# Turning the attention probabilities as two halves of 64 rows, with one PSUM bank holding the same rows of two tiles

## What was changed

The turns of two tiles are made together. A 128 x 128 transpose becomes two of 64 rows (queries) by 128 keys, one on each row half of the array, with 64 moving columns of the identity. Rows 0 to 63 of all four query tiles go to one bank and rows 64 to 127 to the other, for both tiles, so that a bank holds the same row half of two tiles. ScalarE and VectorE read a bank as before, and write it to the two tiles of `pT` in pieces of 64 elements. The turns of both tiles wait for both banks, and the value product of a tile waits for both halves of its pair of tiles.

```diff
--- before.py
+++ after.py
@@ -357,6 +357,15 @@
     def oT_bank(h):
         return rows_ps if at_the_end(h) else oT_ps
 
+    def pT_halves(part, h, first, half):
+
+        at = (RT * h + first) % RING
+        return part[:, at:at + 2].rearrange("p t (q a r) -> p t q a r", a=2, r=P // 2)[:, :, :, half]
+
+    def pT_banked(h, first, half):
+
+        return pT_bank(h, first + half).rearrange("p (t q r) -> p t q r", t=2, r=P // 2)
...
@@ -731,12 +740,11 @@
-        def pT_first(h, t):
+        def pT_first(h, first, half):
             if h is not None:
 
-                act.wait_ge(pT_done, RT * h + t + 1)
-                i = RT * h + t
-                nc.scalar.activation(pT[HI][:, i % RING], pT_bank(h, t), ACT.Copy).then_inc(pT_hi, 1)
+                act.wait_ge(pT_done, RT * h + first + half + 1)
+                nc.scalar.activation(pT_halves(pT[HI], h, first, half), pT_banked(h, first, half), ACT.Copy).then_inc(pT_hi, 1)
...
@@ -752,9 +760,9 @@
-            pT_first(head, 0)
+            pT_first(head, 0, 0)
             next_exps(1)
-            pT_first(head, 1)
+            pT_first(head, 0, 1)
...
@@ -765,8 +773,8 @@
-            pT_first(head, 2)
-            pT_first(head, 3)
+            pT_first(head, 2, 0)
+            pT_first(head, 2, 1)
...
@@ -923,13 +931,12 @@
-        def pT_rest(h, t):
+        def pT_rest(h, first, half):
             if h is not None:
 
-                dve.wait_ge(pT_hi, RT * h + t + 1)
-                i = RT * h + t
-                nc.vector.tensor_tensor(pT[LO][:, i % RING], pT_bank(h, t), exact(pT[HI][:, i % RING]),
-                                        ALU.subtract).then_inc(pT_lo, 1)
+                dve.wait_ge(pT_hi, RT * h + first + half + 1)
+                nc.vector.tensor_tensor(pT_halves(pT[LO], h, first, half), pT_banked(h, first, half),
+                                        exact(pT_halves(pT[HI], h, first, half)), ALU.subtract).then_inc(pT_lo, 1)
 
         def slot(s, follow):
             head, ahead = head_at(s), head_at(s + 2)
@@ -944,7 +951,7 @@
                     if n == 1 and s - 1 in CARRIED:
-                        pT_rest(head_at(s - 1), RT - 1)
+                        pT_rest(head_at(s - 1), 2, 1)
...
@@ -955,10 +962,10 @@
-            pT_rest(head, 0)
+            pT_rest(head, 0, 0)
-            pT_rest(head, 1)
+            pT_rest(head, 0, 1)
...
@@ -1192,36 +1199,40 @@
                         if n == 2:
                             mm.then_inc(scores_done, 1)
 
-        def transpose(h, t, s):
+        def transposes(h, first, s):
             if h is None:
                 return
-            if t == 0:
+            if first == 0:
 
                 pe.wait_ge(probs_ready, 4 * h + 4 + 2 * (1 - h % 2))
                 if h == 0:
 
                     pe.wait_ge(front_read, through("v", 0, 0))
-            i = RT * h + t
-            if roomy(h) and t >= BANKS:
-
-                place = t - (0 if out is None else BANKS)
-                pe.wait_ge(masked, 4 * (HEADS_ALL - 1) + (1, 3, 2, 4)[place])
+            i = RT * h + first
+            if roomy(h) and first >= BANKS:
+
+                places = [first + half - (0 if out is None else BANKS) for half in range(2)]
+                pe.wait_ge(masked, 4 * (HEADS_ALL - 1) + max((1, 3, 2, 4)[place] for place in places))
                 pe.wait_ge(front_read, bank_read(VALUE_BANK if out is None else KEY_BANK, s))
                 if i >= RING:
 
                     pe.wait_ge(oT_done, (i - RING) // RT)
             if roomy(h - 1):
 
-                pe.wait_ge(pT_lo, i - RT + 1)
-            elif roomy(h) and t >= BANKS:
+                pe.wait_ge(pT_lo, i + 1 - RT + 1)
+            elif roomy(h) and first >= BANKS:
                 pass
             elif i >= BANKS:
 
-                pe.wait_ge(pT_lo, i - BANKS + 1)
-            for q in range(RT):
-                mm = nc.tensor.transpose(pT_bank(h, t)[:, q * P:(q + 1) * P],
-                                         probs[:, h % 4, q, t * P:(t + 1) * P], ident[:])
-            mm.then_inc(pT_done, 1)
+                pe.wait_ge(pT_lo, i + 1 - BANKS + 1)
+            for n in range(2):
+                for q in range(RT):
+                    for half in range(2):
+                        own = slice(half * HEAD, (half + 1) * HEAD)
+                        mm = nc.tensor.transpose(pT_banked(h, first, half)[:, n, q],
+                                                 probs[own, h % 4, q, (first + n) * P:(first + n + 1) * P], ident[own, own])
+                        if n and q == RT - 1:
+                            mm.then_inc(pT_done, 1)
 
         def times_values(h, t):
             if h is None:
@@ -1242,7 +1253,7 @@
 
             for i in (HI, LO):
 
-                pe.wait_ge((pT_hi, pT_lo)[i], RT * h + t + 1)
+                pe.wait_ge((pT_hi, pT_lo)[i], RT * h + t // 2 * 2 + 2)
                 mm = nc.tensor.matmul(oT_bank(h)[:], v_sb[:, h // GROUP % 2, t, h % GROUP], pT[i][:, (RT * h + t) % RING],
                                       start=(t == 0 and i == HI), stop=(t == RT - 1 and i == LO))
             if t == RT - 1:
@@ -1256,8 +1267,7 @@
                 keep_busy(rows_ps, REFILL)
             own_first = before and s - 1 in H_AT
             if own_first:
-                transpose(head, 0, s)
-                transpose(head, 1, s)
+                transposes(head, 0, s)
             if ahead is not None and s not in LATE_SCORES:
                 scores(ahead // 2, ahead % 2, s)
             if s in FILL_AT:
@@ -1282,8 +1291,7 @@
                 first_of_two()
             if s in FILL_AT:
                 keep_busy(rows_ps, 12)
-            transpose(head, 2, s)
-            transpose(head, 3, s)
+            transposes(head, 2, s)
             times_values(last_head, 2)
             times_values(last_head, 3)
             if s in LATE_SCORES:
```

More of the change, by code:

```diff
@@ L980, in slot @@
                 norm_again(norm)
-            pT_rest(head, 2)
+            pT_rest(head, 2, 0)
             if s not in CARRIED:
-                pT_rest(head, 3)
+                pT_rest(head, 2, 1)
             if ahead is not None and late:
```

## The program it belongs to

```python
def _L0_gnn_ref(x, adjacency_mask, Wq, Wk, Wv, Wo, bo):
    ...
    sim = jnp.einsum('bhid,bhjd->bhij', q, k) * scale
    sim = jnp.where(adjacency_mask[:, None, :, :], sim, neg)
    attn = jax.nn.softmax(sim, axis=-1)
    out = jnp.einsum('bhij,bhjd->bhid', attn, v)
    out = out.transpose(0, 2, 1, 3).reshape(x.shape[0], x.shape[1], INNER)
    return out @ Wo + bo
...
h = jnp.maximum(_layernorm(x, axis=-1), 0.0)
x = x + _L0_gnn_ref(h, adj, ...)
```

## Baseline

| what | value |
|---|---|
| time, median of 3 runs | 515.27 us (515.14 to 515.45) |
| span of the profiled execution, slowest core | 512.9 us (cores 512.0 to 512.9) |
| TensorE matmul busy | 480.1 us, 94% |
| TensorE weight loads busy | 389.7 us, 76% |
| VectorE, ScalarE, GpSimd busy | 340.8, 340.1, 275.7 us (66%, 66%, 54%) |
| granted TensorE clock, mean | 0.992 on core 1, 0.992 to 0.998 over the cores |
| granted clock from 115 to 215 us | 1.00 |

### Its profile

The page is one execution under the profiler, slowest core; times in us unless marked ns, Lnnn a source line. Parts: engine busy times, 40 slices in busy tenths (PEclk is TensorE's granted clock), DMA queues, the critical chain, the costliest instruction groups (busy, mean ns, idle before and its releaser), DMA issues. The chain is left out here.

```text
span 512.9 us, 7888 instructions; the slowest of 8 cores (512.0 to 512.9 us)
## 1 busy us (share of the span) xinstructions
PE 480.1 (94%) x2808; PEld 389.7 (76%) x2808; DVE 340.8 (66%) x771; ACT 340.1 (66%) x708; POOL 275.7 (54%) x292
## 2 busy tenths in 40 slices
PE   7979989999889999989999999999999999899985
PEld 6657767767667778768888888888788877677774
DVE  5884798679988875885457455453354465988853
ACT  2798858696799985997364554644435445769972
POOL 2676597554965652567754534426244345555560
PEclk9999989999999999999999999999999999989999
DMA  8201100000000000060140000000000020000011
GB/s 200 47 21 43 41 22 22 1 2 1 0 2 0 2 1 0 3 204 10 35 145 0 1 0 2 0 1 0 1 1 1 0 83 1 8 3 2 2 42 42
DMA packets 12727, 12.70 MB, mean 25 GB/s; under 512 B 1680, under 2 KB 11024, under 8 KB 12688
## 3 DMA queue, kind: packets, MB, share of 16 engines
q1 hardware_dynamic: 12688, 12.20, 8.6%
HBM read 11.14 MB, written 1.05 MB: 24 GB/s over the span
## 5 line engine op out<-in xcount | busy, mean ns | idle before, releaser
L596 POOL TENSOR_SCALAR L_probs<-L_probs,L_row_recip 128x512 f32<-128x512 f32 x128 | 87.2, 696 | 85.5 <-DVE L_row_recip L924 85.4
L724 ACT ACTIVATE L_probs<-L_probs,L_row_shift 128x512 f32<-128x512 f32 x128 | 91.7, 717 | 34.0 <-DVE L_row_shift L915 33.8
L915 DVE CUSTOM_DVE_ANT_0 L_probs<-L_scores_ps,L_mask 128x512 f32<-128x512 f32 x128 | 81.7, 684 | 12.1 <-PE L_scores_ps L1189 11.8
L1920 POOL TENSOR_TENSOR L_a<-L_a_full,L_a 128x512 fp32r<-128x512 f32 x32 | 41.5, 1301 | 85.6 <-ACT L_a_full L1955 85.5
L931 DVE TENSOR_TENSOR L_pT<-L_pT_ps,L_pT 128x512 fp32r<-128x512 f32 x116 | 77.3, 682 | 9.6 <-ACT L_pT L739 9.0
L1222 PE MATMUL L_pT_ps<-ident,L_probs 128*128 128x128 f32 x464 | 67.5, 281 | 10.8 <-DVE L_pT L931 7.5
L1246 PE MATMUL L_oT_ps<-L_pT,L_v_sb 128*128 128x512 f32 x248 | 73.4, 418 | 3.8 <-ACT L_oT_part L708 3.8
L1222 PEld LDWEIGHTS L_pT_ps<-ident,L_probs 128*128 128x128 f32 x464 | 50.8, 141 | 30.0 <-DVE L_pT L931 13.5
L739 ACT ACTIVATE L_pT<-L_pT_ps 128x512 fp32r<-128x512 f32 x116 | 65.3, 595 | 2.9 <-PE L_pT_ps L1222 2.3
L1952 ACT ACTIVATE L_a<-L_a_full 128x512 fp32r<-128x512 f32 x32 | 20.2, 633 | 59.8 <-DVE L_a_full L2027 59.8
L1189 PE MATMUL L_scores_ps<-L_kT,L_qT 64*128 64x512 f32 x384 | 55.2, 418 | 3.3 <-DVE L_row_shift L915 1.4
(11 more groups left out here) (181 smaller groups left out, 875.5 us busy)
## 6 DMA issues: line engine op xcount, KB each, us to landing
L_first_stage<-L_qkv SPq DMA_DIRECT2D x6, 256.0 KB, 4.5
L_later_stage<-L_qkv SPq DMA_DIRECT2D x12, 128.0 KB, 2.4
L_w_stage<-L_W_cols SPq DMA_DIRECT2D x2, 512.0 KB, 5.2
L_attn_stage<-L_attn_t SPq DMA_DIRECT2D x4, 256.0 KB, 4.6
L_mix_stage<-L_A_w_t SPq DMA_DIRECT2D x4, 256.0 KB, 5.4
out<-res SPq DMA_DIRECT2D x4, 256.0 KB, 2.7
res<-x SPq DMA_DIRECT2D x4, 128.0 KB, 2.7
adj_sb<-adj SPq DMA_DIRECT2D x2, 256.0 KB, 6.6
```

Of the source, the lines that this page charges most:

```text
L596: nc.gpsimd.tensor_scalar(part, part, row_recip[:, h % 4, q:q + 1], 1.0, ALU.mult, ALU.mult,).then_inc(probs_ready, 1)
L724: nc.scalar.activation(part, part, ACT.Exp, bias=row_shift[:, h % 4, q:q + 1], scale=-1.0, accum_out=row_sum[:, h % 4, q:q + 1],).then_inc ...
L915: nc.vector.tensor_tensor_reduce(probs[:, h % 4, q], scores_ps[:, 2 * m + a], mask[:, b % BATCHES, q], -SCALE, LEAST, ALU.add, ALU.min, ro ...
L1920: nc.gpsimd.tensor_tensor(a_sb[LO][:, t], a_full[:, t], exact(a_sb[HI][:, t]), ALU.subtract).then_inc(tanh_lo, 1)
```

## On the chip

The kernel now needs 1.2% more time.

The kernel after takes 521.56 us (519.63 to 521.76, 4 runs), beside 515.2 us for the kernel before on the same chip: ratio 1.0116, 95% interval 1.0099 to 1.0133. It is slower by about 6 us. A few executions of some of these kernels took 526 to 570 us, with a lower clock on one of the chip's two dies, and the ratios leave them out. The profiled execution has a span of 520.0 us on its slowest core (core 2).

The account below looks back on a forecast made before the run. TensorE, busy 94% of the span, was taken as what the others mostly wait for. Quicker turns -20, switches +13 and banks +6 sum to about 0, leaning slower: 516.5 us, range 503 to 532.

Parts of the forecast that it names:

- quicker turns: Turns of the probabilities on TensorE: 16 half turns in 8 pairs save 0.31 us for two tiles, 20 us in all.
- The rate of the half turns: Turns on TensorE: a pair of half turns estimated at 0.07 us, against 0.108 us from one full-row turn to the next.
- the 534 us forecast for that case: Turns on TensorE: if a pair takes the 0.11 us of the fp32r loads, nothing is saved; time near 534 us.
- That all of the 20 us would count: TensorE's turns: the 20 us saved entered the sum in full, as TensorE is what the others mostly wait for.
- VectorE and ScalarE could not follow every gain: VectorE and ScalarE, busy 66% each: their work is unchanged, so the sum of about 0 leans to slower.
- The switches: TensorE, between full and half rows: about 0.2 us lost each, two more for each of 32 heads, +13 us.
- The banks: Ahead of the turns: both banks must be read before either is filled; losses in half the heads, +6 us.

## Looking back

### Why the prediction was right on slower, and where one of its terms was off

The forecast was 516.5 us (503 to 532), a little slower, as the sum -20 (quicker turns) + 13 (switches of the array between full and half rows) + 6 (both banks must be free before either is filled). Measured: 521.56 us, ratio 1.0116.

**The main cause.** The change adds two costs, each larger than the 6 us lost, a wait for both banks and switches of the array between full and half rows: with the wait for both banks alone, full-row turns kept, the kernel took 522.18 us against 514.71 (+7.5); with two switches of the array per head alone, it took 522.65 us (+8.0); with both, 531.0 us against 514.93 (+16.1). Turning in halves of 64 rows on top of both gives 1.0116 times the kernel before in place of 1.0314, so it returns only 10.2 us of the 20 that it takes off TensorE.

**The rate of the half turns: right.** The forecast took 0.07 us for a pair of half turns, where a full-row turn took 0.108. The trace after has 0.069 us: 16 half turns in 0.71 us, with 229 ns for one, so (0.71 - 0.23) / 7. If a pair had taken 0.11 us, nothing would have been saved; the 534 us forecast for that case lay outside the range of 503 to 532. TensorE is relieved of (8 x 0.108 - 8 x 0.069) x 64 = 20 us, as forecast. Their weight loads, 16 in 0.58 us with 141 ns for one, follow pair by pair after (0.58 - 0.14) / 7 = 0.063 us. The Trainium skill, "TensorE: Matmul & The Clock Gate", section "LDWEIGHTS (loading the stationary operand)", has a load take its columns / 1.2 in ns, which would be 107 ns for these 128 columns; the estimate from it, even with the two halves side by side, is 0.107 us a pair and no gain. Here the measurement decides against it for these f32 loads. For the fp32r loads of the scores the trace agrees with it: four of 64 rows by 128 columns took 0.30 us, 0.11 us from pair to pair.

**That all of the 20 us would count: the step that failed.** Only 10.2 us did. In one slot of the second layer most of it counts: 8.05 us with full-row turns and both costs, 7.50 us in the kernel after, 0.55 us of the 0.62 that two pairs of tiles save. Such slots are only a part of the whole. Where TensorE waits, the quicker turns lengthen the wait: another slot of the same layer takes 11.11 us in the kernel after (from 135.11 us), with 2.6 us of waits for VectorE, and 10.35 us with full-row turns and both costs, with 1.7 us of them. In the first layer there is the clock besides: from the scores near 30 us to those near 52 us the kernel after takes 22.55 us on its slowest core, with the clock at 0.57 from 38 to 46 us, and the kernel with full-row turns and both costs 21.52 us, with the clock at 0.79 there. Over the span TensorE's waits for VectorE ahead of the turns are 25.8 us against 21.2, and those for ScalarE ahead of the value products 5.8 us against 3.3: 7.1 us more. By the starts of the scores on the slowest cores the quicker turns return 1.5 us of about 5 in the first layer, 6.3 of about 10 in the second and 2.0 of about 5 in the last. The forecast said that VectorE and ScalarE could not follow every gain, and left about 2 us for it (516.5 beside the 514.3 of its sum); what did not arrive was 10 us, half of the gain.

**The switches: the cause right, the size too high.** 13 us were forecast, as 0.2 us for each of 64. One half turn with its two switches, added to each head, put the start of the value product 1.17 us behind that of the turns instead of 0.79: 0.38 us for the two and the half turn, so at most 0.19 each, and about 0.16 if the half turn itself takes 0.07 (an estimate). Of 32 x 0.38 = 12 us 8.0 reached the end. Slots without waits grew by the full 0.4 us (7.06 to 7.45), and slots with waits took it up: one with 2.2 us of waits took 10.76 us without the switches and 10.35 us with them. The Trainium skill, "TensorEngine Tiling (Array Packing)", section "Key Properties", says that changing the tiling mode drains TensorE. The trace agrees: half-row turns overlap the full-row product behind them by 0.07 us, full-row turns did by 0.25.

**The banks: the mechanism right, the size partly luck.** 6 us were forecast, 7.5 measured with full-row turns. The rows given for it (0.56 us of turning where 0.44 was left) make 0.12 us a head, about 2 us for half of the 32 heads; the 6 us were a guess on top, and one slot of the second layer grew by 0.57 us with this wait alone (7.06 to 7.63). The trace shows the mechanism named: the first tile's turns used to start right behind the scores, 1.60 us after these began, and now start after 2.45 us, when VectorE has read the last bank of the head before, a read that it had put off behind a mask. TensorE's wait for VectorE ahead of the turns rose from 7.5 us in total to 25.8. With that read put ahead of the mask the kernel after came down from 1.0116 to 1.0052 times the kernel before, while the same edit left the kernel before where it was (0.999, 0.9978 to 1.0002). This is not the whole of the coupling, as part of the wait moved to the turns of the second pair of tiles.

**Not foreseen: the clock.** In the longer waits of the first layer the granted clock of the slowest core fell to 0.51 from 38 to 45 us. With 16 turns of the identity put into one of the waits it was 1.00 there on all eight cores. The stretch from 30 to about 51 us became up to 2.3 us shorter on the cores with the long fall, and the whole kernel 0.9 us shorter, within the intervals. But in that run the clock fell in other places, and over the span it was no higher than before the filling (0.979 to 0.991 against 0.977 to 0.993; the kernel before had 0.992 to 0.998). So the clock's share of the 6 us is open. An upper estimate comes from the mean clocks of the slowest cores: (1 - 0.986) x 520.0 = 7.3 us of full clock lost in the kernel after, (1 - 0.992) x 512.9 = 4.1 us in the kernel before, 3.2 us more. The loss by the banks doesn't need it: with full-row turns and the wait for both banks the clock from 38 to 46 us was 1.00 on all eight cores, and the 7.5 us were lost all the same.

With the measured sizes the sum is -10.2 + 8.0 + 7.5 = +5.3, and +6 us measured. That is no independent check: the 10.2 is itself the distance from the kernel with both costs to the kernel after, and the sum tests only that the two costs add up (15.5 and 16.1 us). That the forecast came within 5 us is in part luck: the gain was taken 10 us too large, the switches 5 us too large, and the two errors stand on opposite sides. What stays open is how the 10 us of gain that didn't arrive divide between the waits and the clock: both were compared on one core of each profile, and no run took either away as a whole.

### What to carry to other kernels

A faster form of a small operation on TensorE is to be priced with what stands on either side of it: each change between full-row and half-row matmuls cost 0.16 to 0.19 us here, so 16 half turns that save 0.31 us hardly pay for two of them. A layout that makes two concurrent matmuls write two banks also ties the release of these banks together; look for a reader that frees one of them late, and move that read forward first. And what is saved on the busiest engine may count only in part when the others are nearly as busy: here TensorE was busy 95% of the time from 115 to 215 us, VectorE and ScalarE 82 and 83%, and half of the saving over the whole kernel arrived. One kernel doesn't set that share for another; time an added or removed cost of the same size.

### What the runs showed of the hardware that was not expected

Two f32 weight loads of 64 rows and 128 columns on the two row halves went together at 0.063 us a pair, faster than the 0.11 us of the fp32r pairs of the scores. Two added costs on TensorE, a wait and a switch, added up almost exactly (7.5 and 8.0 us alone, 16.1 together), though each alone had been partly hidden. And an idle time of 1.94 us ahead of a group of turns, after others of 1.3 and 0.5 us, went before a fall of the granted clock to 0.51 for about 7 us; with 16 turns of the identity in that gap the clock behind it was 1.00 on all eight cores, though on one of them it had fallen before the gap.
